# A mixture-of-experts kernel: three sums taken in turn, a ring of twelve slot tiles and an unrolled sparse stage

### What is the reference?

```python
x = x + tanh(g_xattn[0]) * xattn(layernorm(x), ctx_2048, mask)       # 32 batches of 64 tokens

def ffn(x):                          # xf: 2048 x 256
    shared_out = silu_and_mul(xf @ shared_w1.T) @ shared_w2.T        # inner width 352
    probs = softmax(xf @ gate_w.T)                                   # 16 experts
    routing_weights, selected = top_k(probs, 6)                      # not normalised again
    combine = zeros((T, E)).at[arange(T)[:, None], selected].add(routing_weights)
    act = silu_and_mul(einsum('th,eoh->teo', xf, w1))                # inner width 176
    moe_out = einsum('te,tei,ehi->th', combine, act, w2)
    return moe_out + shared_out

x = x + tanh(g_ffn[0]) * ffn(layernorm(x))
```

### What does the change do?

The kernel gets a third sum in DRAM, set to zero early by one DMA of 2 MB; the scatters take the three sums in turn, so that scatter j waits for scatter j-3 instead of j-2, and the last stage loads three sums and adds twice per group. The ring has 12 slot tiles instead of 8, so that the load of tile j waits for the scatter of tile j-12. The loop over tiles is unrolled: the 111 tiles stand one after another in the program, and the experts' numbers are still loaded into registers eight tiles at a time. All 35 weight pieces are loaded and split before the first tile; TensorE waits for the last of them.

```diff
+ROWS = 3
-RING = 2 * G
+RING = ROWS * G
+NSUM = 3
-LATE_STEP = 2
-    sums_all = [nc.dram_tensor(f"sum_{k}", (1 + N + P, D), f32, kind="Internal").ap() for k in "xy"]
+    sums_all = [nc.dram_tensor(f"sum_{k}", (1 + N + P, D), f32, kind="Internal").ap() for k in "xyz"]
-        ring = rows[:, 0:2, :, :].rearrange("p b t d -> p (b t) d")
+        ring = rows[:, :, :, :].rearrange("p b t d -> p (b t) d")
-        part = sb("part", [P, NGRP, 2, G, D])
+        part = sb("part", [P, NGRP, NSUM, G, D])
...
-        def slot_tiles(eng, step, turn=None, between=None, lag=0):
...
-            with eng.Fori(2, last) as i:
-                experts = turn(i)
-                for k in range(U):
-                    step(i * U + k, k, i, experts)
...
+        def slot_tiles(step, turn=None, lag=0):
+            experts = None
+            for j in range(ST + lag):
+                if turn and j % U == 0:
+                    experts = turn(j)
+                step(j, experts)
...
             for total in sums:
                 sp.dma_start(total[N:N + P, :], pad_rows[:, 0:D]).then_inc(pads_stored, 16)
+            sp.dma_start(sums[2][0:N, :].rearrange("(t p) d -> p t d", p=P),
+                         pad_rows[:, 0:D].unsqueeze(1).to_broadcast([P, T, D])).then_inc(pads_stored, 16)
             load_ctx(1)
...
-            for p in range(LATE, LATE + RAW):
+            for p in range(LATE, len(PIECES)):
                 load_piece(p)
-            def step(j, k, i, offsets):
-                wait(sp, scattered[k % R], ((U // R) * i + k // R - 1) * 16)
-                sp.dma_start(ring[:, k, :], slots[bass.ds(offsets[k], P), :]).then_inc(loaded[k], 16)
-                if isinstance(j, int) and U <= j < U + len(PIECES) - LATE - RAW:
-                    load_piece(LATE + RAW + j - U)
+            def step(j, offsets):
+                if j >= RING:
+                    sp.wait_ge(scattered[(j - RING) % R], 16 * ((j - RING) // R + 1))
+                sp.dma_start(ring[:, j % RING, :], slots[bass.ds(offsets[j], P), :]).then_inc(loaded[j % RING], 16)
...
             pe.wait_ge(table_made, 1)
-            wait_low(pe, LATE - 1)
+            wait_low(pe, len(PIECES) - 1)
...
-                if static and LATE_STEP <= j < LATE_STEP + len(PIECES) - LATE:
-                    high(act, LATE + j - LATE_STEP)
...
-                if static and LATE_STEP <= j < LATE_STEP + len(PIECES) - LATE:
-                    low(dve, nc.vector, LATE + j - LATE_STEP)
...
             for g in range(NGRP):
-                dve.wait_ge(parts_in[g], 32)
-                a, b = (part[:, g, q, :, :].rearrange("p t d -> p (t d)") for q in range(2))
-                nc.vector.tensor_tensor(a, a, b, ALU.add).then_inc(summed, 1)
+                dve.wait_ge(parts_in[g], 16 * NSUM)
+                a, b, c = (part[:, g, q, :, :].rearrange("p t d -> p (t d)") for q in range(NSUM))
+                chained(nc.vector.tensor_tensor(a, a, b, ALU.add), g + 1)
+                nc.vector.tensor_tensor(a, a, c, ALU.add).then_inc(summed, 1)
...
-            def step(j, k, i, experts):
-                wait(pool, scattered[(k - 2) % R], (i * (U // R) + (k - 2) // R + 1) * 16)
+            def step(j, experts):
+                k = j % R
+                if j >= NSUM:
+                    pool.wait_ge(scattered[(j - NSUM) % R], 16 * ((j - NSUM) // R + 1))
                 pool.wait_ge(c_y_made, j + 1)
                 no_wait_in_dma()
                 nc.gpsimd.indirect_dma_start(
-                    out=sums_all[k % 2], out_offset=bass.IndirectOffsetOnAxis(ap=ring[:, k, RID:RID + 1].bitcast(u32), axis=0),
-                    in_=y[:, k % R, :], in_offset=None, bounds_check=N + P,
-                    compute_op=ALU.add).then_inc(scattered[k % R], 16)
+                    out=sums_all[j % NSUM],
+                    out_offset=bass.IndirectOffsetOnAxis(ap=ring[:, j % RING, RID:RID + 1].bitcast(u32), axis=0),
+                    in_=y[:, k, :], in_offset=None, bounds_check=N + P,
+                    compute_op=ALU.add).then_inc(scattered[k], 16)
```

More of the change, by code:

```diff
@@ L56 @@
 BY_POOL = 7
-ROWS = 3
-LATE_STEP = 2
 def srows(c):
@@ L260, in wait_low, with turn_table @@
                 eng.wait_ge(low_by_vector, p - BY_POOL + 1)
-        def slot_tiles(eng, step, turn=None, between=None, lag=0):
-            turn = turn or (lambda i: None)
-            for i in range(2):
-                experts = turn(i)
-                for k in range(U):
-                    step(i * U + k, k, i, experts)
-            if between:
-                between()
-            last = ST // U
-            with eng.Fori(2, last) as i:
[L274 to L289, removed]
+        def slot_tiles(step, turn=None, lag=0):
[4 more added lines that the diff above has]
+                step(j, experts)
+        def turn_table(eng, name, j, before, row, top):
+            first = max(j - before, 0)
+            regs = [eng.alloc_register(f"{name}_table_{j}_{q}") for q in range(j + U - first)]
+            eng.load(regs, tile_table[0:1, row, first:j + U])
+            return {first + q: bass.RuntimeValue.of_register_unchecked(reg, min_val=0, max_val=top)
                     for q, reg in enumerate(regs)}
@@ L366, in _ @@
                 store_shared(n, 1)
-            for p in range(7 + 3 * (NGRP - 1), 18):
+            for p in range(7 + 3 * (NGRP - 1), 21):
                 load_piece(p)
@@ L375, in _ @@
                 sp.dma_start(slots[bass.ds(at, P), :], pad_rows[:, :]).then_inc(pads_stored, 16)
-            for p in range(18, LATE):
+            for p in range(21, LATE):
                 load_piece(p)
@@ L379, in _ @@
             store_shared(NGRP - 1, 1)
-            for p in range(LATE, LATE + RAW):
+            for p in range(LATE, len(PIECES)):
                 load_piece(p)
-            def step(j, k, i, offsets):
-                wait(sp, scattered[k % R], ((U // R) * i + k // R - 1) * 16)
-                sp.dma_start(ring[:, k, :], slots[bass.ds(offsets[k], P), :]).then_inc(loaded[k], 16)
-                if isinstance(j, int) and U <= j < U + len(PIECES) - LATE - RAW:
-                    load_piece(LATE + RAW + j - U)
+            def step(j, offsets):
+                if j >= RING:
+                    sp.wait_ge(scattered[(j - RING) % R], 16 * ((j - RING) // R + 1))
+                sp.dma_start(ring[:, j % RING, :], slots[bass.ds(offsets[j], P), :]).then_inc(loaded[j % RING], 16)
             sp.wait_ge(table_made, 1)
-            sp.wait_ge(pads_stored, 16 * (3 + E))
+            sp.wait_ge(pads_stored, 16 * (2 + NSUM + E))
             for g in range(NGRP):
                 sp.wait_ge(spread[g], 16 * G * TOPK)
-            slot_tiles(sp, step, lambda i: turn_table(sp, i, 0, 1, E * REGION))
+            slot_tiles(step, lambda j: turn_table(sp, "sp", j, 0, 1, E * REGION))
             for k in range(R):
@@ L398, in _ @@
             for g in range(NGRP):
-                for a in range(2):
+                for a in range(NSUM):
                     sp.dma_start(part[:, g, a, :, :],
@@ L588, in _, with transpose_rows @@
                     shared_down(n, h, c)
-            def step(j, k, i, experts):
-                static = isinstance(j, int)
-                def transpose_rows(j1, k1, i1):
-                    pe.wait_ge(loaded[k1], 16 * i1 + 16)
+            def step(j, experts):
+                k = j % 2
+                def transpose_rows(j1):
+                    pe.wait_ge(loaded[j1 % RING], 16 * (j1 // RING + 1))
                     wait(pe, c_xTl_made, j1 - 1)
                     for c in range(KC):
-                        end = nc.tensor.transpose(gT_ps[:, k1 % 2, c * P:(c + 1) * P],
-                                                  ring[:, k1, c * P:(c + 1) * P], identity)
+                        end = nc.tensor.transpose(gT_ps[:, j1 % 2, c * P:(c + 1) * P],
+                                                  ring[:, j1 % RING, c * P:(c + 1) * P], identity)
                     end.then_inc(c_xT_done, 1)
[L604 to L609, removed]
+                if j == 0:
+                    transpose_rows(0)
+                if j + 1 < ST:
+                    transpose_rows(j + 1)
+                if j < ST:
+                    e = experts[j]
                     pe.wait_ge(c_xTl_made, j + 1)
@@ L612, in step @@
                     for c in range(KC):
-                        at = slice((k % 2) * 2 * P + c * P, (k % 2) * 2 * P + (c + 1) * P)
-                        end = split_product(gu_ps[:, k % 2, 0:2 * I], xTh[:, at], xTl[:, at],
+                        at = slice(k * 2 * P + c * P, k * 2 * P + (c + 1) * P)
+                        end = split_product(gu_ps[:, k, 0:2 * I], xTh[:, at], xTl[:, at],
                                             W1h[:, bass.ds(e, 1), c, :].rearrange("p e n -> p (e n)"),
@@ L618, in step @@
                     end.then_inc(c_up_done, 1)
-                if (not static) or 1 <= j <= ST:
-                    k1 = (k - 1) % R
```

(105 more changed lines are left out.)

### What does the profiler show before the change?

The page is one execution under the profiler, slowest core; times in us unless marked ns, Lnnn a source line. Parts: engine busy times, 40 slices in busy tenths (PEclk is TensorE's granted clock), DMA queues, the critical chain, the costliest instruction groups (busy, mean ns, idle before and its releaser), DMA issues.

```text
span 506.5 us, 9589 instructions
## 1 busy us (share of the span) xinstructions
PE 380.3 (75%) x2371; PEld 337.5 (67%) x2372; DVE 285.3 (56%) x861; ACT 211.3 (42%) x588; POOL 292.3 (58%) x253
## 2 busy tenths in 40 slices
PE   1759789698795006977899999889999999899600
PEld 1538578486675005867888888888888888888500
DVE  6455867748754302866556556656556565566302
ACT  2433453432323302754455555545555555555300
POOL 0522687777777770556665666666565656666610
PEclk9999959879788555999999999999999999999955
DMA  8352646736379833576666666666666666666569
GB/s 263 109 152 91 193 143 203 259 120 221 113 236 243 289 129 100 103 169 105 110 109 107 107 107 108 107 108 113 110 109 107 113 111 107 107 109 108 72 183 335
DMA packets 59519, 73.31 MB, mean 145 GB/s; under 512 B 6756, under 2 KB 52070, under 8 KB 59496
## 3 DMA queue, kind: packets, MB, share of 16 engines
q1 hardware_dynamic: 38904, 45.01, 31.6%
q0 software_dynamic: 20592, 28.03, 31.5%
HBM read 36.06 MB, written 36.96 MB: 144 GB/s over the span
## 4 chain that ended last, share of the span: by engine, by line
DMA 43%; PE 22%; issue 12%; POOL 9%; DVE 7%; ACT 3%; SPq 1%; POOLq 1%; ACTq 0%; DVEq 0%
DMA sum_y<-y,rows 28%; POOL slots L1173 8%; DMA sum_x<-y,rows 6%; DMA rows<-slots 6%; PE bank L414 4%; PE bank L434 4%; PE bank L416 3%; PE bank L415 3%; DMA part<-sum_y 2%; DVE stats L841 1%; PE bank L467 1%; PE bank L600 1%; DVE x_in L895 1%; PE bank L431 1%; PE bank L457 1%
## 5 line engine op out<-in xcount | busy, mean ns | idle before, releaser
L1195 POOL DMA_INDIRECT sum_y<-y,rows x55 | 85.3, 1551 | 71.8 <-ACT y L819 59.0
L1173 POOL DMA_INDIRECT slots<-rows,place_ids x96 | 100.4, 1046 | 33.0 <-issue 32.7
L1195 POOL DMA_INDIRECT sum_x<-y,rows x56 | 87.6, 1564 | 49.7 <-ACT y L819 24.3
L600 PE MATMUL bank<-const,rows 128*128 128x128 f32 x222 | 45.8, 289 | 53.0 <-DMA rows<-slots 49.6
L414 PE MATMUL bank<-W1h,xTh 128*128 x222 | 82.7, 373 | 2.4 <-DVE xTl L1100 2.1
L1100 DVE TENSOR_TENSOR xTl<-bank,xTh 128x256 fp32r<-128x256 f32 x111 | 47.0, 424 | 56.5 <-ACT xTh L799 50.9
L416 PE MATMUL bank<-W1h,xTl 128*128 x222 | 72.3, 326 | 0.0
L415 PE MATMUL bank<-W1l,xTh 128*128 x222 | 72.2, 325 | 0.0
L414 PE MATMUL bank<-W,hTh 88*128 x222 | 72.0, 324 | 0.0
L600 PEld LDWEIGHTS bank<-const,rows 128*128 128x128 f32 x222 | 25.4, 143 | 62.7 <-DMA rows<-slots 60.8
L1111 DVE SCALAR_TENSOR_TENSOR gated<-gated,bank 128x176 f32<-128x176 f32 x111 | 37.4, 337 | 52.0 <-ACT gated L808 52.0
(11 more groups left out here) (150 smaller groups left out, 723.8 us busy)
## 6 DMA issues: line engine op xcount, KB each, us to landing
rows<-slots SPq DMA_DIRECT2D x111, 137.0 KB, 2.3
raw<-in_w SPq DMA_DIRECT2D x16, 352.0 KB
raw<-in_w SPq DMA_DIRECT2D x16, 176.0 KB
slots<-pad_rows SPq DMA_DIRECT2D x17, 137.0 KB, 4.3
x_in<-in_x SPq DMA_DIRECT2D x4, 512.0 KB, 3.6
ctxT_in<-in_ctx_t SPq DMA_DIRECT2D x4, 512.0 KB, 5.1
ctx_in<-in_ctx_n SPq DMA_DIRECT2D x4, 512.0 KB, 6.3
sum_x<-x_in SPq DMA_DIRECT2D x4, 512.0 KB, 4.0
```

The costliest lines, as they stand in the source:

```text
L600: end = nc.tensor.transpose(gT_ps[:, k1 % 2, c * P:(c + 1) * P], ring[:, k1, c * P:(c + 1) * P], identity)
L1173: nc.gpsimd.indirect_dma_start(out=slots, out_offset=bass.IndirectOffsetOnAxis(ap=place_ids[:, g % ROWS, t, r:r + 1], axis=0), in_=rows[:, ...
L1195: nc.gpsimd.indirect_dma_start(out=sums_all[k % 2], out_offset=bass.IndirectOffsetOnAxis(ap=ring[:, k, RID:RID + 1].bitcast(u32), axis=0), ...
```

### What were the times without the change?

| quantity | value |
|---|---|
| median of three runs | 507.03 us (505.45 to 507.44) |
| the profiled execution | 508.33 us, span in the trace 506.5 us |
| busy TensorE (PE) / its weight loads (PEld) | 380.3 us (75%) / 337.5 us |
| busy VectorE (DVE) / ScalarE (ACT) / GpSimd (POOL) | 285.3 / 211.3 / 292.3 us |
| adding scatters (POOL, line 1195) | 56 into sum_x, 1564 ns each; 55 into sum_y, 1551 ns each |
| a slot tile's load, issue to landing | 2.3 us (111 loads of 137 KB) |
| 250 to 300 us: PE busy, granted clock, DMA share | 46.23 of 50 us, 1.00, 0.67 |
| 180 to 200 us: PE busy, granted clock, DMA share | 5.17 of 20 us, 0.50, 0.35 |
| bytes moved | 73.31 MB |

### What was predicted before the run?

With three sums TensorE, not the scatters, was to bound the sparse stage at 2.18 us a tile: 26 us less, another 4 us less, about 10 us added, giving 487 us, between 478 and 498 us.

### Did it help?

Run time went up by 3.1%.

The changed kernel took 521.05 us (median of four runs, 519.72 to 525.71) against 506.4 us for the kernel before beside it: 1.0314 times the time, interval 1.0273 to 1.0355. It is slower.

The account below looks back on a forecast made before the run.

Parts of the forecast that it names:

- 2.18 us a tile: Sparse stage: TensorE's forecast pace once scatters no longer hold it, a little above its free 2.12 us.
- 26 us for the pace: Sparse stage: saving forecast from the limit passing to TensorE, 111 tiles x 0.24 us.
- 4 us beside it: Sparse stage: further saving forecast from no weight splits among the first tiles and a shorter drain.
- the main step: Sparse stage: with three sums the limit passes from scatters, 2.42 us a tile, to TensorE at 2.18 us.
- longer queues of scatters: Sparse stage: three scatters in flight, the reason for taking 2.18 us a tile, above TensorE's free 2.12 us.
- The added terms: Start and last stage: costs the change adds, together about 10 us, against 30 us saved.
- 5.5 + 1.2 us: Last stage: four more reads of 0.5 MB, about 5.5 us, and the last second add, 1.2 us.
- 3 us for zeroing the third sum: Start: writing 2 MB near 24 us, ahead of the next context load, forecast to cost 3 us.
- nothing for the early split of the pieces: Before the first tile: splitting all weight pieces first was forecast to cost about nothing.
- The SyncE queue was idle there: Before the first slot load: SyncE idles 17.3 us waiting for the spread, so the early split costs about nothing.
- The strongest way to the other side: Sparse stage: three scatters slow one another, tiles stay at 2.42 us, about 515 us; slower overall was given 0.06.

### Why was the prediction wrong?

The prediction was 487 us, faster; the kernel took 521.05 us, slower.

**The main cause.** Every eight tiles TensorE loads the next expert numbers from a small table into registers, and in the changed kernel this load begins two entries before the group of eight instead of four before it. That start makes it take 2.9 us instead of 0.85 to 1.1 us; with the same twelve numbers fetched, a load took 3.38 us from two entries before the group and 1.10 us from four. TensorE stands still for 1.9 to 2.3 us of it, and behind ten of the 13 pauses the granted clock fell: 0.56 over the 3.8 us behind the pause at 260 us. The two tiles around a load took about 4.5 and, mostly, 3.6 us instead of 2.12 us each. Eight tiles so cost about 20.7 us, more than the 19.8 us of the kernel before and 3 us more than the 17.7 us with the short load; 13 times 3 us, 39 us, account for the 38 us that it cost in all. With the start put back to four entries (12 numbers), and all else of the change kept, the kernel took 483.11 us (0.9485 of the time before, interval 0.9426 to 0.9543); with the later loads left out, 474.11 us; and with the start of two put into the kernel before alone, that one took 518.45 us instead of 507.46 us.

**The step that failed.** The prediction took 2.18 us a tile for TensorE once the scatters no longer hold it, from the 2.12 us between two tiles in the chain of waits. Those two tiles lay between two table loads. The sum had no term for the load at all, although it is made anew in every turn of eight and these lines of the change, which the cut diff above leaves out, move its start from `R` (4) to `2`:

```diff
-            slot_tiles(pe, step, lambda i: turn_table(pe, i, 0 if isinstance(i, int) and i == 0 else R, 0, E - 1),
-                       lambda: wait_low(pe, len(PIECES) - 1), lag=2)
+            slot_tiles(step, lambda j: turn_table(pe, "pe", j, 2, 0, E - 1), lag=2)
```

The trace of before shows 14 such loads of 0.85 us on TensorE's queue and tiles of about 3.0 us around them; they were free only because the scatters were later still: with all but one of them left out the kernel before took 507.36 us (0.9988 of its time, interval 0.9957 to 1.0018). That the moved start would make the load 3.4 times as long could not be read from the trace of before, where no load had such a start; that a load stood in TensorE's way once the scatters went could, and it was worth 9 us even when short (483.11 us with it, 474.11 us with the later loads left out).

**What was right, and how far.** The scatters did set the pace before: their landings hold 34% of that kernel's chain of waits, and it kept its time without TensorE's loads. Three adding scatters in flight do not slow one another: with three sums and the later loads left out every tile from the fourth on took 2.12 us, and a scatter landed in 3.8 us (median) against 4.0 us before. With the load's start put back the stage takes 242.5 us from the first to the last tile's transposes, against 275.6 us before: 33 us less, 2.22 us a tile, where 26 us for the pace and 4 us beside it had been forecast. So the main step, that TensorE becomes the limit, stood, and 483 us is close to the 487 us forecast. That 2.22 us is so near the forecast 2.18 us is in part luck: the prediction allowed 0.06 us for longer queues of scatters, which did not show, and left out the short load, which did. And the parts of the change were not taken apart: in the kernel before the scatters hold back both the next scatter on the same sum and the rows that follow in the ring of eight (TensorE waited 27.4 us for rows from 215 to 440 us). How much of the 33 us is the third sum's and how much the ring's is not shown.

**The added terms.** The end was put at 5.5 + 1.2 us and grew by 6.2 us. The start was put at 3 us for zeroing the third sum and nothing for the early split of the pieces; the first tile came 4.0 us later in the changed kernel and 5.3 us later with the load's start put back. It came 5.0 us later, too, in the changed kernel with two sums, which has no third sum to zero. So the zeroing is not what delays the start. What stands out instead is the early split: its weight pieces are loaded until 193 us (before, these loads stop at 173 us until the tiles begin), the DMA share from 180 to 195 us is 0.89 instead of 0.32, and the last spread of slots landed in 4.6 us instead of 2.6 us. The SyncE queue was idle there, as the prediction said, but the DMA engines were needed by the spread. This is the likeliest account; no run moved the split alone.

**The strongest way to the other side** that the prediction named, scatters that slow one another to 2.42 us a tile, did not happen. The time ended on that side by another way, the register load.

**What the third sum is worth** is open. With the long load the changed kernel took 516.26 us with two sums, 1.0145 of the time before against 1.0314 with three: there the third sum was a loss, since with two sums, too, TensorE waited for nothing but its own load. What two sums would take in the unrolled kernel with the short load was not run. In the run with two sums two scatters on one sum started at least 4.5 us apart, which allows 2.25 us a tile at best. By this estimate two sums come close to the 2.22 us that three reached, and the third one costs 6 us at the end.

The Trainium skill, in "DMA: Bandwidth & Descriptors", section "Latency and other measured facts", gives a floor of about 600 ns for such a load. The trace is near it for eight numbers on VectorE (0.60 us); SyncE's took 0.52 us (median) in the kernel before and a single number on TensorE 0.49 us, so the measured floor is lower here. The page says nothing of the start.

The Trainium skill, in "Runtime: NRT & Kernel Launch", section "Instruction fetch mechanics", says that a load into registers costs about 200 ns a register even in bulk; the page speaks of loads from HBM, and the table here lies in SBUF. The long loads come near that rate, where two numbers more took 0.47 us more; twelve numbers from the better start took 0.85 to 1.1 us in all, under half of it.

### What carries over to other kernels?

When a change takes the wait that paced a stage away, list all that the next engine does in a full period of the stage, its register loads and branches included, and not the pace between two of them: what was hidden becomes the pace. Look in the diff for small numbers that move with the rewrite, as the start of a load does here, and compare the same instruction's duration in both traces before anything larger is blamed. On an engine that is otherwise full, a pause can cost its length and then the slower clock behind it.

### What did the runs show of the hardware?

- A load of table entries into TensorE's registers took 0.85 to 1.1 us (12 numbers) when it began four entries of 4 bytes before a multiple of eight, and 2.65 to 2.9 us (10 numbers) or 3.4 us (12 numbers) from two entries before it. The first load, 8 numbers from a multiple of eight, took 0.79 us in the changed kernel. Other starts were not tried, nor whether VectorE and SyncE, whose loads all began at multiples of eight entries, show the same.
- In the changed kernel, behind ten of 13 pauses of TensorE's matmuls of 1.9 to 2.3 us, the granted clock over the next 3.6 us was 0.53 to 0.70, and behind three 1.00; behind 13 pauses of 0.3 to 0.5 us, with the load's start put back, it was 1.00.
- Three adding scatters in flight, one to each sum, ran at 2.12 us a tile for over 100 tiles, and the straight-line program of that run, 8093 instructions by its page, held TensorE up nowhere among them.
